# Last layer of a four-layer graph network: attention front regrouped over the engines

## The edit

- All five products of `P` with the edge counts are on VectorE, interleaved with the leaky slopes; GpSimd has none.
- The normalised transposed input, the feature weights (times 256) and the score weights are split into two f16 halves. Target rows come straight from a matmul of these halves with a score column broadcast as stationary operand, and VectorE reads them in PSUM; the transposes of columns and the copies out of PSUM are gone. Feature projection and source columns also take the f16 halves, three products for one.
- On VectorE both halves of the masked maximum come one after the other, ahead of the convolutions; the ReLU of `hn` and the copy of the columns go to ScalarE.
- TensorE takes the maximum's transpose and the feature projection ahead of `dbc` and `dt`.
- The absolute value and the ReLU of the softplus are on ScalarE, and its VectorE part stands behind all slopes and products.
- The transposed attention result goes to banks 5 to 7, and its division stands behind the first state's scans.

```
-            for s in POOL_TILES:
-                pool.wait_ge(S("e_exp"), s + 1)
-                pool.tensor_tensor(P[:, s], P[:, s], CT[:, s:s + 1].to_broadcast([T, NH, N]), ALU.mult
-                                   ).then_inc(S("p_pool"), 1)
...
# ScalarE
+            act.activation(gat16[:, 0], W("gat", C * D)..., ACT.Copy, scale=GSCALE).then_inc(S("gat_high"), 1)
...
+            act.wait_ge(S("tr_done"), 4)
+            for c in range(C):
+                act.activation(hT4[:, 0, c], PS[...], ACT.Relu).then_inc(S("hT_ready"), 1)
             act.activation(hn16[:, 0], hn[:, :, :], ACT.Relu).then_inc(S("hn16_ready"), 1)
-            relu_transposed(4, hT)
-            for k in range(2):
-                act.wait_ge(S("l3_mm"), L3[f"stgt{k}_mm"])
-                act.activation(stgt[...], PS[...], ACT.Copy).then_inc(S("stgt_ready"), 1)
+            act.activation(hn[:, :, :], hn[:, :, :], ACT.Relu).then_inc(S("hn_ready"), 1)
+            act.activation(cols[...], PS[0:T, COLS_AT:COLS_AT + NT * NH], ACT.Copy).then_inc(S("ssrc_ready"), 1)
...
+            for s in range(NT):
+                add_source(s, 0)
+            permuted(0); add_source(0, 1); permuted(1); add_source(1, 1)
+            conv_in(0); add_source(2, 1); conv_in(1); add_source(3, 1); add_source(4, 1)
+            gate_z(0); gate_z(1); conv_out(0); conv_out(1)
...
+            projn copy; exponentials(0); parts and dbc copies; exponentials(1)
+            act.wait_ge(S("l3_mm"), L3["dt_mm"])
+            for c in range(C):
+                act.activation(sp_a[:, c], dt_ps, ACT.Abs, bias=pc("dt_b", c))
+                last = act.activation(dtx[:, c], dt_ps, ACT.Relu, bias=pc("dt_b", c))
...
# TensorE
+                for h in (2 * k, 2 * k + 1):
+                    last = wide(STGT_AT[k] + 640 * (h - 2 * k), T,
+                                [(wst16[:, b, c, 1, h:h + 1].to_broadcast([128, T]), hT4[:, a, c])
+                                 for c in range(C) for a, b in HALVES])
...
+            pe.wait_ge(S("mx_ready"), 1)
+            pe.wait_ge(S("xcp_ready"), 2)
+            pe.transpose(... m1 ...)
+            feature projection from hT4, gat16
             dbc, dt
             for k, s in enumerate(range(NT)):
-                if s in POOL_TILES: ...
+                pe.wait_ge(S("p_dve"), s + 1)
...
# VectorE
+            for c in range(C):
+                dve.scalar_tensor_tensor(hT4[:, 1, c], PS[...], 0.0, hT4[:, 0, c], ALU.max, ALU.subtract)
...
             masked_max(0)
+            masked_max(1)
+            maximum over heads and tiles
             convolve(0)
             convolve(1)
-            masked_max(1)
...
+            global maximum (gm)
+            leaky(0); leaky(1); times_edges(0); leaky(2); times_edges(1); leaky(3)
             parts
+            times_edges(2); leaky(4); times_edges(3); times_edges(4)
+            softplus: sp_w, dt, dt + dtx, correction, dtx
...
             for n in range(NS):
                 ...
+                if n == 0:
+                    attention_rows()
```

More of the change, by code:

```diff
@@ L67 @@
 SPLIT = ((0, MAIN), (MAIN, T))
-L3 = {name: i + 1 for i, name in enumerate(["cols_mm", "stgt0_mm", "stgt1_mm", "xs0_mm", "xs1_mm", "in0_mm", "in1_mm",
-                                             "in2_mm", "in3_mm", "dbc_mm", "dt_mm", "mxT", "proj_mm", "attT_mm",
+L3 = {name: i + 1 for i, name in enumerate(["stgt0_mm", "cols_mm", "stgt1_mm", "xs0_mm", "xs1_mm", "in0_mm", "in1_mm",
+                                             "in2_mm", "in3_mm", "mxT", "proj_mm", "dbc_mm", "dt_mm", "attT_mm",
                                              "att_mm"])}
+GSCALE = 256.0
 X_ROWS = list(range(RK)) * 2 + list(range(RK, DB)) * 3
@@ L134, in gnn_kernel @@
         wst = sb("wst", [128, C, 2, NH])
-        cols = sb("cols", [T, NT, 2, NH])
+        cols = sb("cols", [T, NT, NH])
+        wst16 = sb("wst16", [128, 2, C, 2, NH], F16)
         gw_sb = sb("gw_sb", [128, C * R])
@@ L330, in gnn_kernel, with att_at @@
         Y_AT = [5 * BANK + N * c for c in range(C)]
-        POOL_TILES, DVE_TILES = (0, 1, 3), (2, 4)
         STGT_AT = (0, 3 * BANK)
+        COLS_AT = 7 * BANK + 256
+        UNITS = [(u, min(u + 7, NT * NH)) for u in range(0, NT * NH, 7)]
+        def att_at(d, h):
+            u = d * NH + h
+            return (5 + u // 7) * BANK + u % 7 * 65
         keyB_ps = PS[0:T, 3 * BANK:3 * BANK + 640].rearrange("p (s n) -> p s n", s=NT)[:, :, 0:T]
@@ L591, in _ @@
                            ).then_inc(S("hpn_ready"), 1)
+            act.wait_ge(S("w3_in"), 16)
+            act.activation(gat16[:, 0], W("gat", C * D).rearrange("p (c n) -> p c n", c=C), ACT.Copy, scale=GSCALE
+                           ).then_inc(S("gat_high"), 1)
             act.wait_ge(S("agg2_mm"), 1)
@@ L597, in _ @@
             norm_sqrt(4)
+            act.wait_ge(S("tr_done"), 4)
+            for c in range(C):
+                act.activation(hT4[:, 0, c], PS[:, 2 * c * BANK:2 * c * BANK + 640]
+                               .rearrange("p (s n) -> p s n", s=NT)[:, :, 0:T], ACT.Relu).then_inc(S("hT_ready"), 1)
             act.wait_ge(S("hn_ready"), 4)
             act.activation(hn16[:, 0], hn[:, :, :], ACT.Relu).then_inc(S("hn16_ready"), 1)
-            relu_transposed(4, hT)
-            for k in range(2):
-                act.wait_ge(S("l3_mm"), L3[f"stgt{k}_mm"])
[L603 to L608, removed]
+            act.wait_ge(S("hn16_ready"), 2)
+            act.activation(hn[:, :, :], hn[:, :, :], ACT.Relu).then_inc(S("hn_ready"), 1)
+            act.wait_ge(S("l3_mm"), L3["cols_mm"])
+            act.activation(cols[:, :, :].rearrange("p s h -> p (s h)"), PS[0:T, COLS_AT:COLS_AT + NT * NH], ACT.Copy
+                           ).then_inc(S("ssrc_ready"), 1)
+            act.wait_ge(S("ssrc_ready"), 1)
             def add_source(s, k):
@@ L615, in add_source, with permuted @@
                 last.then_inc(S("source_added"), 1)
+            def permuted(c):
+                act.wait_ge(S("l3_mm"), L3[f"xs{c}_mm"])
+                act.activation(xsT[:, c], xs_ps(c), ACT.Copy).then_inc(S("xsT_ready"), 1)
             def conv_in(c):
@@ L627, in gate_z @@
                 act.activation(zT[:, c], in_ps(C + c), ACT.Silu).then_inc(S("zT_ready"), 1)
-            add_source(0, 0)
+            for s in range(NT):
+                add_source(s, 0)
+            permuted(0)
+            add_source(0, 1)
+            permuted(1)
+            add_source(1, 1)
             conv_in(0)
-            add_source(1, 0)
+            add_source(2, 1)
             conv_in(1)
[L633 to L636, removed]
+            add_source(3, 1)
+            add_source(4, 1)
             gate_z(0)
             gate_z(1)
+            conv_out(0)
             conv_out(1)
[L640 to L648, removed]
             def exponentials(s):
@@ L655, in _ @@
                            .rearrange("p (c n) -> p c n", c=C), ACT.Exp).then_inc(S("A_exp"), 1)
+            act.wait_ge(S("l3_mm"), L3["proj_mm"])
+            act.activation(projn[:, :, :, 0:FH], nat_all(0).rearrange("p s (h f) -> p s h f", h=NH), ACT.Copy,
+                           scale=1 / GSCALE).then_inc(S("projn_ready"), 1)
             act.wait_ge(S("gm_ready"), 1)
             exponentials(0)
+            act.wait_ge(S("l3_mm"), L3["dbc_mm"])
+            act.activation(parts, PS[:, 6 * BANK:6 * BANK + N], ACT.Copy).then_inc(S("dbc_ready"), 1)
+            act.activation(dbc, PS[:, 6 * BANK:6 * BANK + N], ACT.Copy).then_inc(S("dbc_ready"), 1)
+            exponentials(1)
+            act.wait_ge(S("l3_mm"), L3["dt_mm"])
+            for c in range(C):
+                dt_ps = PS[:, 5 * BANK + N * c:5 * BANK + N * c + N]
+                act.activation(sp_a[:, c], dt_ps, ACT.Abs, bias=pc("dt_b", c))
+                last = act.activation(dtx[:, c], dt_ps, ACT.Relu, bias=pc("dt_b", c))
+            last.then_inc(S("sp_abs"), 1)
             act.wait_ge(S("sp_abs"), 1)
             act.activation(sp_e, sp_a, ACT.Exp, scale=-1.0).then_inc(S("sp_exp"), 1)
-            for s in range(1, NT):
+            for s in range(2, NT):
                 exponentials(s)
@@ L975, in _, with target_rows @@
             transposes(hn, 4)
-            pe.wait_ge(S("hT_ready"), 14)
-            pe.wait_ge(S("wst_ready"), 1)
+            pe.wait_ge(S("gat_low"), 2)
+            pe.wait_ge(S("hT4_low"), C)
+            def target_rows(k):
+                for h in (2 * k, 2 * k + 1):
+                    last = wide(STGT_AT[k] + 640 * (h - 2 * k), T,
+                                [(wst16[:, b, c, 1, h:h + 1].to_broadcast([128, T]), hT4[:, a, c])
+                                 for c in range(C) for a, b in HALVES])
+                last.then_inc(S("l3_mm"), 1)
+            target_rows(0)
             for s in range(NT):
                 for c in range(C):
-                    last = mm(PS[0:T, s * 2 * NH:(s + 1) * 2 * NH], hT[:, c, s * T:s * T + T],
```

(117 more changed lines are left out.)

24 lines of the change are left out of this document (9 added, 15 removed).

## What the kernel has to compute

```
h = relu(layernorm(x))                           # 625 nodes, 256 features
# graph attention: 4 heads of 64, 10000 edges
proj = (h @ gat_w.T).reshape(n, NH, FOUT)
s_src = sum(proj * gat_a_src, -1)
s_tgt = sum(proj * gat_a_tgt, -1)
e = leaky_relu(s_src[src] + s_tgt[tgt], 0.2)
exp_e = exp(e - max(e))
denom = segment_sum(exp_e, tgt)
attn = exp_e / (denom[tgt] + 1e-16)
agg = segment_sum(proj[src] * attn[:, :, None], tgt)
# Mamba over the nodes in the order of a permutation
xz = h[perm] @ in_proj_w.T;  xc, z = split(xz)
xc = silu(conv(xc, 4 taps) + conv_b)
dbc = xc @ x_proj_w.T
dt = softplus(dbc[:, :16] @ dt_proj_w.T + dt_proj_b)
h_t = exp(dt * A) * h_{t-1} + (dt * xc) * B_t    # 16 states, 625 steps
y = ((h_t @ C_t) + xc * D) * silu(z) @ out_proj_w.T
# two layer norms, a gate, a feed-forward part, a layer norm
```

## The kernel as it stood

| | |
|---|---|
| median of 3 runs | 662.86 us (660.79 to 667.97) |
| profiled execution | 668.17 us, its span 666.4 us, mean granted TensorE clock 0.862 |
| busy over the span | TensorE 478.7, VectorE 440.6, ScalarE 222.7, GpSimd 176.8 us |
| busy from 414.3 to 517.0 us (4 stretches summed) | TensorE 66.7, VectorE 75.9, ScalarE 49.4, GpSimd 16.5 us |
| granted clock in those four stretches (from 414.3, 446, 467 and 493.5 us) | 0.81, 0.74, 0.69, 0.79 |

### Profiler output for the unedited kernel

The page is one execution under the profiler, slowest core; times in us unless marked ns, Lnnn a source line. Parts: engine busy times, 40 slices in busy tenths (PEclk is TensorE's granted clock), DMA queues, the critical chain, the costliest instruction groups (busy, mean ns, idle before and its releaser), DMA issues.

```text
span 666.4 us, 10789 instructions
## 1 busy us (share of the span) xinstructions
PE 478.7 (72%) x3683; PEld 377.8 (57%) x3688; DVE 440.6 (66%) x868; ACT 222.7 (33%) x339; POOL 176.8 (27%) x127
## 2 busy tenths in 40 slices
PE   1677788994899777776566577975537677785792
PEld 1577766584899677775466354734214344464561
DVE  6665884226555659673862697587993999969605
ACT  5435443101344100000862322287332455421310
POOL 0000000200000288877587000000630366650000
PEclk9878898996899889998777859688758699987986
DMA  5000010004488333333229610000000000000001
GB/s 173 2 2 0 1 40 25 1 1 157 144 279 265 120 70 83 85 85 87 77 68 174 224 41 0 1 0 0 0 1 0 0 0 1 0 1 0 1 0 38
DMA packets 18405, 37.45 MB, mean 56 GB/s; under 512 B 8856, under 2 KB 10900, under 8 KB 17604
## 3 DMA queue, kind: packets, MB, share of 16 engines
q1 hardware_dynamic: 8126, 26.58, 12.5%
q0 software_dynamic: 10240, 10.33, 6.8%
HBM read 24.37 MB, written 12.44 MB: 55 GB/s over the span
## 4 chain that ended last, share of the span: by engine, by line
PE 46%; DVE 18%; POOL 12%; issue 11%; ACT 8%; DMA 3%; DVEq 0%; SPq 0%; ACTq 0%; POOLq 0%
POOL A L429 12%; PE PS L895 8%; PE PS L728 8%; PE PS L798 7%; PE PS L738 6%; PE PS L839 5%; DVE A L1551 3%; PE PS L936 3%; PE PS L1036 2%; DMA A<-table,idx 2%; DVE st L1147 2%; PE PS L719 1%; PE PS L1055 1%; DVE PS L1544 1%; DVE A L1512 1%
## 5 line engine op out<-in xcount | busy, mean ns | idle before, releaser
L429 POOL DMA_INDIRECT A<-table,idx x80 | 108.3, 1354 | 138.6 <-issue 128.9
L798 PE MATMUL PS<-A 125*125 (+1 forms) x1520 | 115.0, 241 | 33.0 <-issue 19.9
L798 PEld LDWEIGHTS PS<-A 125*125 125x125 f16 x1520 | 111.0, 154 | 36.9 <-issue 36.9
L1385 DVE TENSOR_SCALAR A<-iota,edgef,A 125x626 f16<-125x626 f16 x160 | 63.9, 473 | 18.9 <-PE PS L785 18.2
L728 PE MATMUL PS<-A 128*125 128x256 f16 (+1 forms) x330 | 58.7, 340 | 10.8 <-ACT A L694 4.6
L728 PEld LDWEIGHTS PS<-A 128*125 128x125 f16 (+1 forms) x330 | 50.2, 171 | 17.3 <-ACT A L694 5.3
L445 POOL TENSOR_TENSOR A<-A 128x625 f32<-128x625 f32 x32 | 41.2, 1291 | 56.1 <-ACT A L680 30.2
L895 PE MATMUL PS<-A 128*125 128x256 f16 x480 | 54.1, 275 | 2.1 <-DVE A L1340 2.1
L895 PEld LDWEIGHTS PS<-A 128*125 128x125 f16 x480 | 53.9, 138 | 2.2 <-issue 2.2
L738 PE MATMUL PS<-A 128*128 128x512 f32 (+5 forms) x140 | 42.1, 462 | 9.0 <-ACT A L623 4.7
L936 PE MATMUL PS<-A 125*125 125x256 f16 x200 | 33.7, 336 | 19.3 <-ACT A L577 8.4
(11 more groups left out here) (250 smaller groups left out, 737.4 us busy)
## 6 DMA issues: line engine op xcount, KB each, us to landing
table<-A SPq DMA_DIRECT2D x16, 560.0 KB
A<-in_w SPq DMA_DIRECT2D x16, 256.0 KB, 4.1
A<-in_w SPq DMA_DIRECT2D x1, 2560.0 KB, 9.0
A<-in_w SPq DMA_DIRECT2D x1, 1536.0 KB, 8.6
counts<-A SPq DMA_DIRECT2D x1, 1367.2 KB
A<-counts SPq DMA_DIRECT2D x1, 1367.2 KB
A<-table,idx POOLq DMA_INDIRECT x80, 4.0
A<-in_rows SPq DMA_DIRECT2D x1, 1280.0 KB, 11.7
```

The lines of the kernel that those rows point to most:

```text
L429: pool.indirect_dma_start(gath_of(t // GR, t % GR), None, table.rearrange("r n f -> (r n) f"), bass.IndirectOffsetOnAxis(idx[:, t:t + 1], ...
L798: mm(PS[0:T, at_:at_ + T], src_[:, s * T:s * T + T], onehot, start=False, stop=False, skip_group_check=True)
L1385: last = dve.tensor_scalar(wohs[j][:, k], iota[0:T, :], edgef[:, 0, ds(t, 1)], wsplit[:, k, ds(t, 1)], ALU.is_equal, ALU.mult)
```

## Measured

Faster: a run takes 2.8% less time than it did.

The changed kernel takes 643.64 us, the median of 4 runs (642.63 to 647.93), against 661.83 us (660.58 to 667.97) for the kernel before beside it. The ratio is 0.972, with a 95% interval of 0.9684 to 0.9756: 18.2 us less, between 16 and 21.

What follows compares the result with a forecast made beforehand. A relay between ScalarE, TensorE and VectorE, VectorE the heaviest, was taken to bound the front from 414 to 518 us. The attention ending at about 485 instead of 509 us gave 663 - 24 = 639 us, range 631 to 649.

Steps and rivals of the forecast that it cites:

- The order of the maxima: VectorE ahead of the first leaky slope: maxima no longer half behind convolutions; slopes start near 446 us, 10 us won.
- The blocking between VectorE and GpSimd: Three VectorE operations beside GpSimd's products: read as stalls on something shared, about 14 us together.
- moving the products: Edge products from GpSimd to VectorE: three more cost 8 us and win back 14 us of stalls.
- Target rows 4 us earlier: Start of the last layer's front: target rows ready some 4 us earlier, at about 421.5 us.
- the convolutions were put at 9 us: VectorE ahead of the first slope: maxima run to 436 us, convolutions to 445.
- The sum of 24 us: End of the last layer's attention: done at about 485 us instead of 509, taken whole off 663 us.
- both legs end near 485 us: End of the front: VectorE's softplus ends near 485 us, TensorE's attention at about 485 us.
- The division, 2.2 us: Division of the attention, put at 2 us: moves behind the first scans, stays on VectorE, gains nothing.
- the weight conversions fall into idle time: Conversions of weights before 414 us, ahead of the last layer's input: they fall into idle time.
- The strongest way to the other side: Long VectorE operations stay (14 us) and TensorE's lower clock costs 15 us: 668 us with both; chance of slower 0.02.

Runs made afterwards that it cites:

- the second trace of the kernel before: The kernel before with no edit, traced a second time; it took 664.58 us, its span 662.8, and its stretch from input to first scan 103.75 us.

## Afterwards

### Why the prediction was right, and what it sized wrongly

The kernel became 18.2 us faster (661.83 to 643.64 us). The main cause is VectorE's order in the last layer's front: from the layer's input to the first scan of the state loop the traces show 103.6 and 103.8 us before and 79.5 us after. Of these 24 us, 8.9 lie ahead of the first leaky slope, which starts 32.9 instead of 41.8 us after the input, and 15.1 behind it. Of the 15.1 us, the pairs of traces give 4.1 to the move of the products off GpSimd in the old order, 10.4 to the rest of the new order, and 0.7 to putting the products between the slopes.

- **The order of the maxima was right.** The forecast had the first slope 10 us earlier: 4 us from target rows that are ready sooner, the rest because all maxima stand ahead of the convolutions, and the maximum's transpose ahead of `dbc` and `dt`. It came 8.9 us earlier, nearly all of it by the order. Before, VectorE idled 3.34 us ahead of the first convolution and read the transposed maximum 5.3 us after it had the maxima (with 2.1 us of other work in between, now placed later); after, both gaps are gone. With the second half of the maxima put back behind the convolutions the kernel took 657.23 us, a ratio of 0.988 to the kernel before in place of 0.972. That is an upper bound, since the target rows then also block PSUM banks that TensorE waits for.
- **The blocking between VectorE and GpSimd was right.** Three VectorE operations of 5.5 to 6.3 us beside GpSimd's products were read as stalls. With the old order kept and only the products moved to VectorE, the same operations took 0.81, 1.46 and 1.45 us. With the new order and only the products put back on GpSimd, operations on both sides grew again (a slope from 2.75 to 7.61 us, a product on GpSimd to 7.57 us) and the kernel took 652.31 us, ratio 0.983. The forecast priced the move at 14 us of stalls won less 8 us of products, 6 us net; putting it back lengthened the stretch to the first scan by 5.6 us. The Trainium skill, in "SBUF — State Buffer", section "Who interferes with whom", says that GpSimd and a VectorE instruction with two SBUF inputs or in a two-port mode exclude each other for a whole instruction. The trace agrees: the slope ends 2.6 us after GpSimd's product ahead of it (alone it takes 2.75), and the next product 4.9 us after the slope (alone 5.1).
- **But moving the products is not most of the gain.** Alone, in the old order, it was worth 3.0 us of the stretch from input to first scan (ratio 0.992), as 4.1 us won behind the first slope less 1.1 by which that slope came later. TensorE lost the lead of two tiles that it had won during the stalls, since all products then stood behind the slopes and half the softplus. The rest behind the first slope comes from what now stands behind the products, which two kernels show that both have all five products on VectorE behind all slopes. In the old order the way from the first slope to the first scan is 57.7 us, in the new one 47.3. VectorE reaches its first product 4.9 us sooner, because the softplus stands behind the products and 3.1 us of it are ScalarE's; the attention takes 1.3 us less at a granted clock of 0.92 in place of 0.87; and from the attention's end to the first scan it is 4.2 us less, with the division of 2.2 us gone from there. No run moves the softplus alone.
- **Target rows 4 us earlier was wrong.** The first maximum starts 10.9 us after the input, and 11.0 or 12.1 us in the two traces of the kernel before. The three-product matmul on halves saves the copy and the columns, but TensorE came to it from 5.75 us of idleness with its clock at 0.50. Its ten transposes took 2.35 us, and the first target rows 6.11 us, where the same 24 matmuls took 3.44 us a little later at a clock of 1.00. The kernel before meets the lower clock too, in one trace of two: the transposes took 1.29 us after 2.3 us of idleness and 2.34 us after 5.0. With TensorE kept busy until shortly before the input the maxima started 8.8 us after it and the whole stretch was 3.0 us shorter. That the clock stands at half its level after idleness is also how the Trainium skill has it, in "TensorE: Matmul & The Clock Gate", section "What's actually happening"; the granted clock of 0.50 in this stretch agrees. That the first slope still came near the forecast is in part luck: the convolutions were put at 9 us and took 6.3 (438.10 to 444.44), which hid most of the missing 4 us.
- **The sum of 24 us was the mis-sized term.** It took the end of the attention for the end of the stretch. The attention did end 25.0 us earlier relative to the input (94.8 to 69.7). But between its end and the second state's scans 3 us are lost, and the gain there is 22 us. VectorE's softplus ends at 484.03 us, 2.2 us after TensorE, and only then does VectorE copy its part of the result. TensorE waits 3.35 us and transposes at a clock of 0.50, in 4.43 us instead of 2.66. The forecast had seen both legs end near 485 us, and left out that they meet and that the transposes come behind both. Some of the 3 us is chance of the trace: the same transposes took 3.39 us in the second trace of the kernel before, and 2.98 us in the changed kernel with half of the maxima put back, after the same wait of 3.35 us. The division, 2.2 us, comes before the second state's scans instead of the first ones, and stays on VectorE's path, as forecast.
- **That the weight conversions fall into idle time was half wrong.** VectorE works from 395.0 to 408.4 us without a break, with 1.0 us of conversions in it. In the second trace of the kernel before the same piece of its program, from the start of the first bias addition to the start of the residual, takes 9.4 us, here 10.1.
- **What stays open.** 22 us less the 0.8 us of those conversions makes 21 us by traces, at the edge of the measured 16 to 21 us. The remaining 3 us to the median are not attributed: single runs of the kernel before spread from 660.6 to 668.0 us, and its two traces differ by 3.8 us outside the changed stretch.

The strongest way to the other side, long VectorE operations with causes of their own and TensorE at its lower clock through the attention, did not happen: the attention took 4.8 us a tile at a granted clock of 0.88, and the operations shrank.

### What to carry to other kernels

An operation that takes several times its usual length beside GpSimd's work is a stall, and can be priced by the same operation elsewhere in the trace. Moving work off GpSimd pays little, though, as long as the consumer waits for something later in the same engine's program: here 3 of 24 us came from the move alone, 5.6 once the order had changed, and the rest from what was put ahead of and behind it. When a forecast has two engines finishing at the same moment, look at what comes next and needs both: an early end of one of them is lost, as with the products placed behind all slopes, which delayed the end of the attention by 4.9 us and the first scan by 0.8.

### What the runs showed of the hardware

- VectorE and GpSimd take turns by whole operations, in both directions: with three products put back on GpSimd, a 2.75 us slope took 7.61 us, and a GpSimd product of about 5.1 us took 7.57 us because it was issued while that slope was pending. The blocking also hit a subtraction on 64 partitions (0.81 us, stretched to 5.56).
- TensorE's granted clock stayed at 0.50, its lower level, through 9.0 us of the kernel before in which TensorE was busy for 8.7: the 20 matmuls of the columns (8 columns each) and the 20 transposes of the target rows. Each line gives a stretch and its length, the busy time (and instructions) of TensorE, its weight loads, VectorE, ScalarE and GpSimd, then the granted clock, the DMA share and GB/s. The first line is the stretch ahead, in which TensorE was idle half of the time:
```profile
414.30:417.00 2.70, 1.34 (x11) 1.10 (x11) 1.45 (x1) 2.50 (x3) 0.00 (x0) 1.00 0.00 0
417.00:421.50 4.50, 4.26 (x20) 4.17 (x20) 0.24 (x3) 0.00 (x0) 0.00 (x0) 0.50 0.00 0
421.50:426.00 4.50, 4.45 (x21) 4.39 (x22) 1.43 (x2) 1.21 (x1) 0.00 (x0) 0.50 0.00 0
```
